# The label's factor of a merged four-layer kernel: one product of 96 columns, or blocks of 32 columns in four places of a bank and a product that sums them

### Which function is being tuned?

```python
# x: (64, 64, 1024); each step is a residual
x = x + conv(x, K) masked by length         # K: 64 kernels of 1024 from a state-space model
x = x + x @ W1.T + 2 * gated language LoRA  # gates from the top 2 of 8 logits
x = x + x @ W2.T + ((x @ lora_A[label]) @ lora_B_w.T) * 0.5   # rank 32, 5 labels
x = x + x @ w_eff.T                         # w_eff: weight snapped to a codebook, plus a LoRA
```

### Which lines change?

`Bw` holds the 32 columns once. The label's factor is computed by a new job (mt = 10, `BW`) that stands before the language's job (mt 8): eight products of 32 columns, inner block kt into the 32 partitions number kt % 4 of the bank, so that each quarter of the partitions sums two of the eight blocks. ScalarE copies the bank to `Bw_parts`. The job mt 9 is then one product of `adder`, zeros and ones of 128 x 96, with `Bw_parts`: it sums the four parts, and gives the result three times. Each quarter has eleven jobs in the rotation of banks rather than ten.

```diff
-    Bw3 = place("Bw3", [P, NC, 3 * RL], F32)
+    Bw = place("Bw", [P, NC, RL], F32)
+    Bw_parts = place("Bw_parts", [P, QO], F32)
+    adder = place("adder", [P, 3 * RL], F32)
...
+        BW = MT + 1
         for q in range(QUARTERS):
             for mt in range(MT + 1):
+                order += [("m", q, BW)] if mt == MT - 1 else []
                 order += [("m", q, mt)]
...
 # GpSimd
-                for n in range(3):
-                    pool.tensor_scalar(Bw3[:, :, n * RL:(n + 1) * RL], BwIn[:, :, :], 0.5, None, ALU.mult).then_inc(bw_ready, 1)
+                pool.tensor_scalar(Bw[:, :, :], BwIn[:, :, :], 0.5, None, ALU.mult).then_inc(bw_ready, 1)
+                block = [slice(n * RL, (n + 1) * RL) for n in range(P // RL)]
+                step(pool.tensor_tensor(adder[:, block[0]], ident[:, block[0]], ident[:, block[1]], ALU.add))
+                step(pool.tensor_tensor(adder[:, block[1]], ident[:, block[2]], ident[:, block[3]], ALU.add))
+                step(pool.tensor_tensor(adder[:, block[2]], adder[:, block[0]], adder[:, block[1]], ALU.add))
+                for n in range(2):
+                    pool.tensor_scalar(adder[:, block[n]], adder[:, block[2]], 1.0, None, ALU.mult).then_inc(bw_ready, 1)
...
                         pool.wait_ge(m_taken, n + 1)
+                        if mt == BW:
+                            pool.wait_ge(m_lo, n)
+                            pool.sem_inc(m_lo, 1)
+                            continue
...
 # TensorE
-                    rows = 3 * RL if mt == MT else P
+                    if mt == BW:
+                        for kt in range(NC):
+                            rows = slice(kt % 4 * RL, (kt % 4 + 1) * RL)
+                            last = pe.matmul(m_bank(n)[rows, 0:QO], Bw[:, kt, :], A3[q % 2][:, kt, :], start=(kt < 4), stop=(kt >= 4))
+                        last.then_inc(m_full, 1)
+                        return
+                    if mt == MT:
+                        pe.wait_ge(m_taken, mno["m", q, BW] + 1)
+                        pe.matmul(m_bank(n)[0:3 * RL, 0:QO], adder[:, :], Bw_parts[:, :], start=True, stop=True).then_inc(m_full, 1)
+                        return
                     for kt in range(NC):
-                        lhs = Bw3[:, kt, :] if mt == MT else QT[:, kt, mt * P:(mt + 1) * P]
+                        lhs = QT[:, kt, mt * P:(mt + 1) * P]
...
-                        last = pe.matmul(m_bank(n)[0:rows, 0:QO], lhs, A3[q % 2][:, kt, :], start=(kt == 0), stop=(kt == NC - 1))
+                        last = pe.matmul(m_bank(n)[:, 0:QO], lhs, A3[q % 2][:, kt, :], start=(kt == 0), stop=(kt == NC - 1))
...
 # ScalarE
+                        act.wait_ge(m_full, n + 1)
+                        if mt == BW:
+                            act.activation(Bw_parts[:, :], m_bank(n)[:, 0:QO], ACT.Copy).then_inc(m_taken, 1)
+                            continue
                         rows, hi, _ = m_parts(q, mt)
-                        act.wait_ge(m_full, n + 1)
```

### What did one profiled run look like?

The page is one execution under the profiler, slowest core; times in us unless marked ns, Lnnn a source line. Parts: engine busy times, 40 slices in busy tenths (PEclk is TensorE's granted clock), DMA queues, the critical chain, the costliest instruction groups (busy, mean ns, idle before and its releaser), DMA issues.

```text
span 1013.5 us, 16370 instructions
## 1 busy us (share of the span) xinstructions
PE 994.4 (98%) x4767; PEld 799.7 (79%) x4767; DVE 823.2 (81%) x1617; ACT 454.1 (45%) x867; POOL 285.6 (28%) x343
## 2 busy tenths in 40 slices
PE   6999999999999999999999999999999999999997
PEld 3455558888888878888888888888888888888886
DVE  5499897989855688888888888888888888888863
ACT  1352523552367354534544355443544445454431
POOL 6300100644444422232222322233222332223200
PEclk9999999999999999999999999999999999999999
DMA  8602010100202444454445545455454544545321
GB/s 293 123 22 77 7 42 1 42 1 1 42 1 46 73 81 86 84 104 82 85 80 92 101 77 90 76 104 93 74 91 77 104 89 78 88 81 104 64 41 42
DMA packets 314676, 74.44 MB, mean 73 GB/s; under 512 B 290434, under 2 KB 307138, under 8 KB 314642
## 3 DMA queue, kind: packets, MB, share of 16 engines
q1 hardware_dynamic: 313634, 73.28, 37.6%
q10 hardware_dynamic: 1008, 0.76, 0.3%
HBM read 57.08 MB, written 16.91 MB: 73 GB/s over the span
## 4 chain that ended last, share of the span: by engine, by line
PE 95%; ACT 2%; DVE 1%; issue 1%; ACTq 1%; DMA 0%; SPq 0%; DVEq 0%
PE bank L719 34%; PE bank L942 13%; PE bank L884 11%; PE bank L709 10%; PE bank L740 4%; PE bank L689 4%; PE bank L700 4%; PE bank L678 4%; PE bank L895 2%; PE bank L864 2%; PE bank L746 1%; PE bank L730 1%; PE bank L824 1%; PE bank L903 1%; PE bank L667 1%
## 5 line engine op out<-in xcount | busy, mean ns | idle before, releaser
L719 PE MATMUL bank<-Mh,strips_r 128*128 128x512 f32 x1020 | 289.1, 395 | 0.0
L719 PEld LDWEIGHTS bank<-Mh,strips_r 128*128 128x128 f32 x1020 | 189.8, 188 | 41.1
L1015 ACT ACTIVATE SK<-ZZ 64x448 f32<-64x448 f32 x128 | 73.8, 577 | 214.9 <-DVE ZZ L1352 212.6
L719 PE MATMUL bank<-Ml,strips_r 128*128 128x512 f32 x510 | 160.0, 395 | 0.0
L501 POOL TENSOR_TENSOR Cl<-QC,Ch 128x256 fp32r<-128x256 f32 x32 | 24.1, 755 | 445.5 <-ACT Ch L997 445.5
L1352 DVE SCALAR_TENSOR_TENSOR ZZ<-ZZ,coef 128x192 f32<-128x192 f32 (+1 forms) x256 | 116.5, 495 | 10.1 <-DVE ZZ L1343 0.3
L719 PEld LDWEIGHTS bank<-Ml,strips_r 128*128 128x128 f32 x510 | 95.9, 188 | 22.5
L884 PE MATMUL bank<-E,A 128*128 128x512 f32 (+1 forms) x352 | 112.1, 477 | 0.8 <-ACT A L1085 0.8
L709 PE MATMUL bank<-Mh,strips_r 128*128 128x296 f32 x512 | 110.8, 300 | 0.3 <-DVE strips_r L1371 0.3
L884 PEld LDWEIGHTS bank<-E,A 128*128 128x128 f32 x352 | 56.8, 191 | 51.6 <-issue 50.2
L709 PEld LDWEIGHTS bank<-Mh,strips_r 128*128 128x128 f32 x512 | 85.0, 188 | 6.9 <-DVE strips_r L1371 6.3
(11 more groups left out here) (303 smaller groups left out, 1794.5 us busy)
## 6 DMA issues: line engine op xcount, KB each, us to landing
X<-in_x SPq DMA_DIRECT2D x256, 64.0 KB, 2.8
XT<-in_x SPq DMA_DIRECT2D x256, 64.0 KB, 2.6
out_x<-O SPq DMA_DIRECT2D x62, 256.0 KB, 3.2
toep<-kpad SPq DMA_DIRECT2D x128, 64.0 KB, 2.2
E<-in_L_cond_W SPq DMA_DIRECT2D x8, 512.0 KB, 9.2
vq<-in_L_cond_weight SPq DMA_DIRECT2D x8, 512.0 KB, 3.6
W2s<-in_L_cond_W SPq DMA_DIRECT2D x7, 512.0 KB, 4.5
LA<-in_L_cond_lora_A SPq DMA_DIRECT2D x8, 80.0 KB, 3.6
```

Of the source, the lines that this page charges most:

```text
L719: pe.matmul(psO[nh][:, :], xs[:, c, :], ms[:, c, nh * BANK:(nh + 1) * BANK], start=(c == 0 and n == 0), stop=False)
L1015: act.activation(SK[ri * N:(ri + 1) * N, hh, :].rearrange("p (c b) -> p c b", b=B), ZZ[hh * N:(hh + 1) * N, :, ri, :], ACT.Copy).then_inc( ...
```

### How long did it take before?

| | before |
|---|---|
| time, median of 3 runs | 1013.91 us (1013.37 to 1016.0) |
| the profiled execution: its own time, its span | 1015.38 us, 1013.5 us |
| mean granted TensorE clock | 0.998 |
| TensorE busy (matmul) | 994.4 us, 98% |
| VectorE busy | 823.2 us, 81% |
| ScalarE busy | 454.1 us, 45% |
| GpSimd busy | 285.6 us, 28% |
| chain that ended last: share of TensorE, of line 942 in it | 95%, 13% |

### Faster or slower?

About level: a run takes 0.32% less time than it did.

| | before | after |
|---|---|---|
| time, median of 8 runs each | 1014.39 us (1013.37 to 1016.0) | 1011.26 us (1010.12 to 1012.41) |
| ratio of the times, 95% interval | | 0.9968 (0.9959 to 0.9977) |
| the profiled execution: its time, its span | 1015.38 us, 1013.5 us | 1011.42 us, 1009.6 us |
| TensorE, busy | 994.4 us | 987.3 us |
| from the first product of the `m` jobs to the loop | 157.64 us | 154.54 us |

The kernel became 0.3% faster, about 3.1 us; the interval reaches from 0.23% to 0.41%. Of the 3.9 us between the two spans, 1.2 are there before anything that the change touches on TensorE: the first products of the merged weights start at 30.82 us before and at 29.61 us after, and over these two profiles and the five experiments that start lies anywhere from 29.6 to 30.9 us.

What follows compares the result with a forecast made beforehand. TensorE was taken to bound the stage building the merged matrices, about 184 to 341 us. Quarter gains of 0.7, 0.7, -1.6 and 1.3 us summed to 1.1 us faster, 1012.8 us, range 1008.8 to 1019.2.

Steps and rivals of the forecast that it cites:

- within 0.3%: Whole kernel: time stays within 0.3% of the kernel before, no measurable change; chance 0.37.
- faster by over 0.3%: Whole kernel: time falls by more than 0.3%; chance 0.33, against 0.30 for slower by over 0.3%.
- That width saves nothing and only overlap between places does: Label's product: 96 columns take as long per record as 128, so narrower blocks save only if run side by side.
- That the overlap would be partial and the blocks take 1.9 us: Blocks before the language's product: each product's second record overlaps the next product's first, about nine records, 1.9 us.
- full overlap: Blocks in different places of the bank run wholly side by side, taking 0.9 us; kernel about 1009.8 us.
- That the label's product had covered a wait: Quarter ends: its 3.46 us hid waits for the next weight; gains 0.7 us in the first two quarters, -1.6 third.
- That the last quarter would gain 1.3 us: Last quarter: ends the stage with 3.47 us of the same work, gives back a toep wait of 0.6; gains about 1.3.
- That full overlap would give 1009.8 us: Whole kernel: if the blocks overlap fully and take 0.9 us, the time is about 1009.8 us.
- That nothing might overlap, 1019.1 us, nearly as likely as the main case: Blocks take 3.46 us, quarters lose 0.9, 0.9, 3.2 and 0.3; about 1019.1 us, given nearly the likeliest case's chance.
- main case: Likeliest case: blocks overlap partly and take 1.9 us per quarter; kernel 1.1 us faster, 1012.8 us.

### Why was the prediction right or wrong?

The kernel became faster because blocks of 32 columns in four different places of a bank run side by side on TensorE: eight of them hold it for 1.00 us, where the one product of 96 columns held it for 3.46 us. This happens once in each of four quarters of the last weight (256 output columns each). More than half of what it freed came back as waits for the next quarter's weight, which TensorE transposes, ScalarE copies and GpSimd completes by adding the identity; 3.1 us were left. The language's product, a full-width job that stands between the blocks and the adder's product, marks the time below.

The time, 1011.26 us against 1014.39 before, lay in the forecast range of 1008.8 to 1019.2. The forecast of 1012.8 stood for a gain of 1.1 us, not measurable; the measured gain is nearly three times that, 0.32% with an interval of 0.23% to 0.41%, at the edge between two cases that it held about equally likely, "within 0.3%" and "faster by over 0.3%".

*That width saves nothing and only overlap between places does*: right, and this is the main cause of the gain. Four records of the blocks start within 20 ns. With all eight blocks in one place and nearly all else kept, they took 3.58 us and the kernel 1020.47 us, 9 us more.

*That the overlap would be partial and the blocks take 1.9 us*: this is the step that failed. It assumed that products start in the program's order, both records of one in one place, so that only the second record of one could overlap the first of the next. Measured was 1.00 us, the case that the prediction called full overlap (0.9 us). With neighbouring blocks put into the same place the blocks still took 1.02 us, so the program's order hardly matters. Around the blocks TensorE lost another 0.2 us: from the start of the transposes ahead of them to the end of the language's product 5.09 us passed, where it had been 3.89 without them, so a block job costs 1.2 us in all.

*That the label's product had covered a wait*: right in mechanism, wrong in size. Each quarter puts out 3.46 us and takes in 1.2 for the blocks and 0.43 for the adder, 1.83 net or 7.3 us in all, and only 3.1 arrived. By quarter:

| us gained | 1st | 2nd | 3rd | last | sum |
|---|---|---|---|---|---|
| predicted | 0.7 | 0.7 | -1.6 | 1.3 | 1.1 |
| the same with 1.2 us for the blocks | 1.4 | 1.4 | -0.9 | 2.0 | 3.9 |
| measured | 0.94 | 0.81 | -0.20 | 1.55 | 3.1 |

In the first two quarters the waits were some 0.5 us longer than predicted. It counted 1.2 us from the language's product to the end of ScalarE's copies, and no more. In the first quarter ScalarE was late with other work and also made the adder wait. In the second GpSimd's additions ended last, at 253.63 us, 0.09 us before the next quarter's start; the trace of before had them end some 3 us behind the language's product there, much as in the third quarter, but the prediction used them in the third alone. In the third quarter the additions did end last (290.12 us, next start 290.22), as forecast, but they took 0.86 us instead of the 2.19 of before, with VectorE idle beside them, and so the wait was about 0.8 us shorter. These errors partly cancel: with the blocks' time put right the sum is within 1 us of the measured one, and that is in part luck.

When the transposes of the next quarter's weight were moved one job earlier, so that copies and additions were done in time, the second quarter took 34.47 us, which is the 36.29 of before less the full 1.83. The kernel before did not gain from this move (36.29 us). That is the experiment behind this part; for the first and third quarters the waits are read from the trace.

*That the last quarter would gain 1.3 us*: measured 1.55. There TensorE also needs `toep`, convolution kernels that a DMA loads. The wait for the first `toep` went, and one of 0.74 us for the second came: its load starts only once the first is used, and the 3.46 us that had covered it are gone.

*That full overlap would give 1009.8 us*: this does not follow from the prediction's own terms. With 0.9 us for the blocks they give 1.7, 1.7, -0.6 and 2.3, which is 5.1 us and 1008.8.

*That nothing might overlap, 1019.1 us, nearly as likely as the main case*: this did not happen, but its price was well estimated, as the run with all blocks in one place took 1020.47 us.

With the transposes earlier and ScalarE's sines moved out of their way the kernel took 1009.61 us, and not the 1008.2 estimated for the case that nothing else limits: new waits of about 1.5 us came in the last quarter, for results of VectorE and GpSimd that use the sines. How much of the 4.2 us ScalarE's copies and GpSimd's additions each hold in the changed kernel was not separated further.

### What carries over to other kernels?

Where a product has only 32 output columns and sums over several blocks, spread the blocks over the four places of a bank: here four ran in the time of one. The price is a copy out of the bank, 0.4 us on ScalarE, and a product with zeros and ones, 0.43 us on TensorE, which adds the places and in the same time gives the sum three times. Before counting the gain, look at what the removed work had covered, on every engine and at every place where it stood: here 4.2 of 7.3 us did not arrive, 3.9 of them in the first three quarters, as waits for copies and additions that had been hidden. Moving what is waited for earlier helps only if the engine that serves it has no long work ahead of the next thing that is needed.

### What did the runs show of the hardware?

Float32 products of 32 columns (each two records, 256 moving columns) in different 32-partition places of one bank overlap nearly perfectly: 16 records in 1.00 to 1.02 us against 3.58 us in one place, a factor of 3.5. The Trainium skill, TensorE: Matmul & The Clock Gate, Part 3: Packing small matmuls, gives a speedup of 2.38 for three column tiles of 32; no run here used three.

Going from full-width products to blocks and back costs about 0.2 us beside the blocks' own 1.00 us, seen as 3.67 us instead of 3.46 for the product behind them. That product's first weight load starts only with the product itself, at 248.37 us, where it otherwise runs ahead of it (249.20 and 249.31 us in the kernel before). The Trainium skill, TensorEngine Tiling (Array Packing), Key Properties, says that a change of tiling mode drains the engine; the 0.2 us and the late weight load agree with that.

Two additions on GpSimd, 128 x 128 numbers each, took 0.86 us beside an idle VectorE (third quarter after) and 4.96 us beside a working one (second quarter after). In the seven profiles each took 0.45 us only where VectorE was idle, and 0.71 to 2.50 us elsewhere. That VectorE's work is the cause was not tested by a run of its own.

The granted clock fell to 1.2 GHz in some executions, just after short products with 16 moving columns for the convolution kernels had alternated with full ones. The profile of before shows it by stretches (us, busy of PE, PEld, DVE, ACT and POOL, then the granted clock and DMA):

```profile
315.00:320.50 5.50, 5.50 (x43) 5.30 (x42) 4.04 (x8) 2.15 (x4) 3.88 (x6) 1.00 0.53 84
320.50:324.00 3.50, 3.50 (x10) 2.76 (x10) 2.08 (x8) 1.10 (x4) 0.00 (x0) 0.51 0.16 24
324.00:330.00 6.00, 6.00 (x32) 5.03 (x32) 1.71 (x4) 5.19 (x12) 1.46 (x3) 1.00 0.13 24
```

Of the kernel before, runs with a mean clock of 0.997 or 0.998 took 1015.2 to 1016.0 us, those with 0.999 or 1.00 took 1013.3 to 1014.5. Among the runs of either kernel with 0.999 or more the medians are 1014.05 (18 runs) and 1011.23 us (7 runs), so the clock is not what makes the change faster. With the transposes moved in the changed kernel six of ten runs had 0.994 and took 3.2 us longer than the other four. What decides whether the clock falls in a given run stays open.
